# Group 2's weights issued after V has landed, and V and the first probabilities split ahead of the keys in group 0

## The chip, the cores and the metric

The kernel runs on the 8 cores of one Trainium2 chip, one batch row on each core and nothing exchanged between them. The time is the device time of the slowest core, in microseconds (us). Each core has TensorE (PE in the rows; PEld is its weight load), VectorE (DVE), ScalarE (ACT), GpSimd (POOL) and SyncE (SP), each with an instruction stream of its own that works in order; semaphores join them. Transfers issued by SP and POOL run on the core's 16 DMA engines.

## The reference

For each batch row x of 128 tokens by 512: a first attention behind an adapter matrix, added to x; a second attention whose keys and values come from a paged cache of 512 positions and from the 128 new tokens, in 8 key groups of 4 query heads with 128 channels; and a feed-forward layer with low-rank factors, added again.

```python
x = x + attn(cond(x, weight, adapter_ids), wq, wk, wv, wo)
# cond2, for each of 8 groups of 4 query heads:
q = rope(rmsnorm(x @ Wq)); k = rope(rmsnorm(x @ Wk)); v = x @ Wv
k_all = concat([k_cache[block_table], k]); v_all = concat([v_cache[block_table], v])
probs = softmax(where(valid, q @ k_all.T * SCALE, -1e30))
o = probs @ v_all                     # all groups side by side, then @ Wo
x = x + ffn(o @ Wo, gate, kernel, bias, lora_A, lora_B, lora_A_shared, lora_B_shared)
```

## The kernel before

Each engine has a program written out by hand, in the order in which it runs. A first phase computes the adapter, the first attention and x1; then come the 8 groups of the second attention (`first_group`, six times `middle_group`, `last_group`), each overlapping the projections of the next group with its own softmax and products, and then the feed-forward layer.

For precision, an operand of the second attention is split into a high part (rounded to the fast matmul type, names ending in `_h`) and a low part (the rest, `_l`), and a product takes three matmuls: high by high, and the two mixed ones. Most high parts are made by ScalarE and most low parts by VectorE; of a group's projection weights (`w_raw`, 4 chunks of 128 x 768) VectorE and ScalarE make the high parts (`split_weight`, L573 and L961) and GpSimd the low parts (L363). V's high part is ScalarE's (`v_high`, L955), its low part GpSimd's (`split_v`, L400).

Group 0 on TensorE: scores (`scores2`), the projection of group 1 (`proj`), the transposes of the probabilities of chunks 0 to 2 (`p2T`, L1372), those of group 1's cached keys (`cached_kT`, L1318) and of x1 (`x1_back`). Then the products with V, one per chunk of 128 keys (`pv`, L1409), with the transposes of chunks 3 and 4 and two small matmuls between them that sum the low-rank factor B (`factor_b_sum`, L1242), and then the transposes of group 1's queries (`q2T`, L1298) and key (`new_kT`), with which group 1 begins. `pv(0, 0)` waits for VectorE's rotation of group 1's key (`rope_k`, L620 and L621) and low part of its new V (`new_v_low`, L577), whose PSUM bank it overwrites, for V's low part, and for the first chunk of probabilities (`pT2_high`, L975, and for the third matmul `pT2_low`, L680). `factor_b_sum` waits for the low part of group 1's cached keys (`cached_kT_low`, L651), whose PSUM bank it overwrites; `cached_kT_high` (L935) makes their high part.

On GpSimd the first low part of group 2's weights is followed by the sum of group 1's rotated key (L395), the small steps of the norms (`newton`) and the sum of its rotated queries (`rope_q`, L390), for which `q2T` waits.

V comes by four indirect gathers of GpSimd, 512 KB each, issued (L321) when the gathered keys have landed; all four raise one semaphore, `ld_v`. The other loads are SP's, in its order; the weights of group 2 (L270) come after the low-rank factor B and ahead of output weights, shared factors, bias, FFN kernel and the weights of group 3. They wait for the first projection (`pe_q_first`), whose weights they overwrite, and for a step of the first norms (`po_nr_x`).

Of the kernel before, what the change touches and what calls it, by code (L numbers as in the profile page):

```python
# [16 lines left out]
C = D // P  # L17
# [53 lines left out]
def build_program(nc, I, out):  # L71
    ctx = ExitStack()
    with ctx:
# [3 lines left out]
        def f32(ap):  # L77
            return ap.bitcast(F32)
# [98 lines left out]
        def ev(name):  # L177
            if name not in sem_of:
                sem_of[name] = ctx.enter_context(nc.semaphore(name))
            return sem_of[name]  # L180

        def since(e, name, n):
            if n >= 1:
                e.wait_ge(ev(name), n)
# [20 lines left out]
        def head_cols(g):  # L205
            return slice(HD2 * g, HD2 * (g + 1))
# [6 lines left out]
        def pool_lows(g, chunks=C):  # L213

            return C * (g - 1) + chunks
# [47 lines left out]
        def sync_program(e):  # L263
            def load_weight(g):

                if g == 2:
                    e.wait_ge(ev("pe_q_first"), 2)
                if g > 2:
                    e.wait_ge(ev("lo_w"), pool_lows(g - 2))
                e.dma_start(w_raw[g % 2][:, :, :], I["w_qkv2"][g, :, :, :]).then_inc(ev(f"ld_w{g % 2}"), 16)  # L270

            def load_output_weight(g):

                since(e, "pe_wo2", g - 1)
                e.dma_start(wo2_w[g % 2][:, :, :], I["w_o2"][g, :, :, :]).then_inc(ev(f"ld_wo2_{g % 2}"), 16)

            e.dma_start(ids[:, :], I["ids"]).then_inc(ev("ld_ids"), 16)
            e.dma_start(xT[:, :, :], I["x_t"]).then_inc(ev("ld_xT"), 16)
            e.dma_start(smalls[:, :], I["smalls"]).then_inc(ev("ld_smalls"), 16)
            e.dma_start(consts[:, :], I["consts"]).then_inc(ev("ld_consts"), 16)  # L280

            e.wait_ge(ev("ld_lw1"), 16)
            for c in range(C):
                e.dma_start(wa[:, c, :], I["w_qkv1"][:, c, :]).then_inc(ev(f"ld_wa{c}"), 16)
            e.dma_start(la[:, :, :], I["lora_a"]).then_inc(ev("ld_la"), 16)
            load_weight(1)
            e.dma_start(wo1[:, :, :], I["w_o1"]).then_inc(ev("ld_wo1"), 16)
            load_weight(0)
            e.wait_ge(ev("ld_k"), 16 * C)
            e.dma_start(lb[:, :, :], I["lora_b"]).then_inc(ev("ld_lb"), 16)  # L290

            e.wait_ge(ev("po_nr_x"), 2)
            load_weight(2)
            load_output_weight(0)
            e.dma_start(a_eff[:, :, RANK:], I["a_shared"]).then_inc(ev("ld_ffn"), 16)
            e.dma_start(b_eff[RANK:2 * RANK, :], I["b_shared"]).then_inc(ev("ld_ffn"), 16)
            e.dma_start(b_eff[2 * RANK:, :], I["bias"]).then_inc(ev("ld_ffn"), 16)
            e.wait_ge(ev("pe_factor_b"), 1)
            e.dma_start(kern[:, :, :], I["ffn_kernel"]).then_inc(ev("ld_ffn"), 16)
            for i in range(GROUPS):  # L300
                if i + 3 < GROUPS:
                    load_weight(i + 3)
                if i + 1 < GROUPS:
                    load_output_weight(i + 1)
            for half in range(2):
                cols = slice(D // 2 * half, D // 2 * (half + 1))
                e.wait_ge(ev("dv_y"), half + 1)
                e.dma_start(out[:, cols], y[:, cols]).then_inc(ev("st_y"), 16)
            e.wait_ge(ev("st_y"), 32)
# [135 lines left out]
        def vector_program(e):  # L445
# [170 lines left out]
            def rope_k(i):  # L616
                k = b5[:, 0:HD2].rearrange("p (a d) -> p a d", a=2)
                t = [tabs[:, 2 + part, :].rearrange("p (a d) -> p a d", a=2) for part in range(2)]
                e.wait_ge(ev("ac_vn"), i + 1)
                e.tensor_tensor(qk[:, R2, :, :], k, t[0], ALU.mult).then_inc(ev("dv_k_rope"), 1)  # L620
                e.tensor_tensor(qk_sin[:, R2, :, :], k[:, ::-1, :], t[1], ALU.mult).then_inc(ev("dv_k_rope"), 1)  # L621
# [26 lines left out]
            def cached_kT_low(i):  # L648
                e.wait_ge(ev("ac_kt"), i + 1)
                since(e, "pe_s2", R2 * i)  # L650
                e.tensor_tensor(KT_l[:, 0:CACHED], b0, f32(KT_h[:, 0:CACHED]), ALU.subtract)\  # L651
                    .then_inc(ev("dv_kt"), 1)
# [23 lines left out]
            def pT2_low(i, c):  # L676
                n = KC * i + c
                hi, lo = pT2_parts(i, c)
                e.wait_ge(ev("ac_pt"), n + 1)
                e.tensor_tensor(lo, pT2_bank(i, c), f32(hi), ALU.subtract)\  # L680
                    .then_inc(ev("dv_pt"), 1)
# [51 lines left out]
            def first_group():  # L733
                probabilities(0)
                split_weight(2, 0)
                cached_kT_low(1)
                pT2_low(0, 0)
                new_v_low(1)
                rope_k(1)
                pT2_low(0, 1)  # L740

                rope_q(1)
                pT2_low(0, 2)
                pT2_low(0, 3)
                scale_k(1)
                pT2_low(0, 4)
                split_weight(2, 2)
                q2T_low(1)
                new_kT_low(1)
# [83 lines left out]
        def scalar_program(e):  # L833
# [108 lines left out]
            def q2T_high_first(part):  # L942
                cols = slice(QC // 2 * part, QC // 2 * (part + 1))
                e.wait_ge(ev("pe_tq_first"), part + 1)
                e.activation(QT_h[:, cols], (b1, b7)[part][:, cols], ACT.Copy).then_inc(ev("ac_qt_first"), 1)
# [6 lines left out]
            def v_high(i):  # L952
                e.wait_ge(ev("ld_v"), 16 * C)
                since(e, "pe_pv", KC * i - 1)
                e.activation(V_h[:, :, :], v_raw[:, :, head_cols(i)], ACT.Copy).then_inc(ev("ac_vh"), 1)  # L955
# [14 lines left out]
            def pT2_high(i, c):  # L970
                n = KC * i + c
                e.wait_ge(ev("pe_pt"), n + 1)
                if not own_place(i, c):
                    since(e, "pe_pv", n - 2)
                e.activation(pT2_parts(i, c)[0], pT2_bank(i, c), ACT.Copy).then_inc(ev("ac_pt"), 1)  # L975
# [25 lines left out]
            def first_group():  # L1001
                for h in range(R2):
                    exp2(0, h)
                q_squares(1)
                k_squares(1)
                v_high(0)
                cached_kT_high(1)
                pT2_high(0, 0)
                log_mean(1)
                rstd_guess(1)  # L1010
                pT2_high(0, 1)
                pT2_high(0, 2)
                pT2_high(0, 3)
                pT2_high(0, 4)
                factor_b_sum_out()
                x1_out()
                q2T_high(1)
                new_kT_high(1)
                split_weight(2, 1)
                split_weight(2, 3)  # L1020
# [60 lines left out]
            rstd_guess(0, QUERIES)  # L1081
            new_kT_high(0)
            q2T_high_first(1)
            first_group()
            for i in range(1, GROUPS - 1):
                middle_group(i)
# [6 lines left out]
        def tensor_program(e):  # L1093
# [144 lines left out]
            def factor_b_sum(half):  # L1238
                cols = slice(D // 2 * half, D // 2 * (half + 1))
                e.wait_ge(ev("dv_factor_b"), 1)  # L1240
                e.wait_ge(ev("dv_kt"), 2)
                e.matmul(b0[0:RANK, cols], rank_of_row, factor_parts[:, cols], start=True, stop=True)\  # L1242
                    .then_inc(ev("pe_factor_b_sum"), 1)
# [238 lines left out]
            def first_group():  # L1482

                for half in range(2):
                    for h in range(2):
                        scores2(0, h, (half,))
                q2T_first(1)

                proj(1, 0, range(C // 2))
                scores2(0, 2)  # L1490
                scores2(0, 3)
                proj(1, 0, range(C // 2, C))
                proj(1, 1)

                for heads in ((0, 1), (2, 3)):
                    for c in range(PT_PLACES):
                        p2T(0, c, heads)
                cached_kT(1)

                x1_back()  # L1500
                factor_b_sum(0)
                pv(0, 0)
                p2T(0, 3)
                pv(0, 1)
                p2T(0, 4)
                factor_b_sum(1)
                pv(0, 2)
                pv(0, 3)
                q2T(1)
                new_kT(1)  # L1510
                pv(0, 4)
# [160 lines left out]
```

## Time and profile before

| | before |
|---|---|
| time, median of 3 runs | 205.38 us (204.33 to 205.57) |
| time of the profiled execution | 205.92 us |
| its span on the slowest core (core 6) | 204.1 us |
| spans of the 8 cores | 199.8 to 204.1 us |
| busy share of PE / DVE / ACT / POOL on core 6 | 95% / 71% / 58% / 54% |
| mean DMA rate on core 6 | 163 GB/s |

The span runs from the first to the last instruction of a core; the time of an execution lies a little above its longest span. In the rows below, a time at the start of a row is from the span's start; "idle before" stands in brackets at the row's end, with what ended it. Buffer numbers are left out of names, so `wg_h` stands for the high parts of both weight buffers, and `bank` and `pair` for PSUM banks.

### The profile page before, as it was taken

The numbers are of one execution on the slowest core, as the hardware profiler recorded it, in microseconds if no ns is written. First come the engines' busy times: TensorE is split into PE (matmuls) and PEld (weight loads), VectorE is DVE, ScalarE is ACT, GpSimd is POOL, SyncE is SP. The second block draws the span as 40 slices with busy tenths as digits, with TensorE's granted clock in tenths as the row PEclk, the third lists the DMA queues.
The fourth block names the chain that finished last, engine by engine and source line by source line (L and its number), as shares of the span: only waits on it lengthen the run. The fifth ranks groups of instructions, "written<-read, shape, count | busy, mean of one in ns | idle before, by whom it ended". The sixth has DMA issues, their size and how long they took to land.

```text
span 204.1 us, 3576 instructions; the slowest of 8 cores (199.8 to 204.1 us)
## 1 busy us (share of the span) xinstructions
PE 193.2 (95%) x1121; PEld 155.0 (76%) x1121; DVE 144.9 (71%) x386; ACT 117.5 (58%) x351; POOL 109.8 (54%) x131
## 2 busy tenths in 40 slices
PE   7589999999975999999999999999999999999994
PEld 6479554797874688688689868868986886877993
DVE  1710698319949489878898799889879987777441
ACT  2220899216572589647846765784676579574400
POOL 4601536966017582894599089459908945570000
PEclk9979999999997899999999999999999999999999
DMA  5799999739999938246252614715001400500001
GB/s 105 154 220 333 334 321 335 273 121 279 315 350 300 354 165 301 41 177 207 101 206 42 270 31 175 246 69 206 3 0 32 173 0 3 207 0 2 3 0 51
DMA packets 6388, 33.19 MB, mean 163 GB/s; under 512 B 1345, under 2 KB 1857, under 8 KB 3810
## 3 DMA queue, kind: packets, MB, share of 16 engines
q1 hardware_dynamic: 4898, 27.72, 40.3%
q0 software_dynamic: 1472, 5.24, 8.9%
q8 instruction: 9, 0.15, 0.3%
q14 instruction: 9, 0.07, 0.1%
HBM read 32.70 MB, written 0.26 MB: 162 GB/s over the span
## 4 chain that ended last, share of the span: by engine, by line
PE 76%; DMA 13%; ACT 5%; DVE 2%; issue 2%; POOL 1%; SPq 0%; ACTq 0%
PE bank L1409 12%; PE pair L1425 10%; DMA w_raw<-in_w_qkv 6%; PE bank L1372 5%; ACT p L863 5%; PE pair L1357 4%; DMA wa<-in_w_qkv 4%; PE pair L1353 4%; PE pair L1354 4%; PE pair L1372 3%; PE bank L1281 3%; PE bank L1282 3%; PE bank L1285 3%; DMA lw<-in_adapters,rows 2%; PE bank L1203 2%; PE pair L1453 2%
## 5 line engine op out<-in xcount | busy, mean ns | idle before, releaser
L363 POOL TENSOR_TENSOR wg_l<-w_raw,wg_h 128x768 fp32r<-128x768 f32 x24 | 43.9, 1863 | 3.8 <-DVE wg_h L573 2.9
L967 ACT ACTIVATE prob<-prob,stats 128x640 f32<-128x640 f32 x32 | 26.6, 832 | 11.6 <-DVE stats L661 11.6
L661 DVE CUSTOM_DVE_ANT_0 prob<-pair,key_mask,stats 128x640 f32<-128x640 f32 x32 | 28.0, 877 | 5.8 <-PE pair L1357 5.8
L390 POOL TENSOR_TENSOR qk<-qk,qk_sin 128x512 f32<-128x512 f32 x7 | 9.0, 1279 | 28.1 <-DVE qk_sin L589 28.0
L1425 PE MATMUL pair<-wo_w,OT 128*128 128x512 f32 x48 | 21.6, 592 | 0.0
L1353 PE MATMUL pair<-KT_h,QT_h 128*128 128x320 f32 x64 | 20.4, 319 | 0.0
L975 ACT ACTIVATE PT_h<-bank 128x512 fp32r<-128x512 f32 x26 | 15.4, 598 | 8.6 <-PE bank L1372 8.6
L1357 PE MATMUL pair<-KT_h,QT_l 128*128 128x320 f32 x64 | 19.9, 310 | 0.1
L1354 PE MATMUL pair<-KT_l,QT_h 128*128 128x320 f32 x64 | 19.8, 309 | 0.0
L680 DVE TENSOR_TENSOR PT_l<-bank,PT_h 128x512 fp32r<-128x512 f32 x26 | 17.3, 680 | 2.6 <-ACT PT_h L975 2.6
L400 POOL TENSOR_TENSOR V_l<-v_raw,V_h 128x512 fp32r<-128x512 f32 x8 | 11.7, 1461 | 13.2 <-ACT V_h L955 13.2
L673 DVE TENSOR_SCALAR prob<-prob,stats 128x640 f32<-128x640 f32 (+2 forms) x33 | 17.9, 564 | 0.3
L1372 PE MATMUL bank<-consts,prob 128*128 128x128 f32 x104 | 15.9, 279 | 0.1
L1425 PEld LDWEIGHTS pair<-wo_w,OT 128*128 128x128 f32 x48 | 8.7, 190 | 8.6 <-issue 8.6
L1372 PEld LDWEIGHTS bank<-consts,prob 128*128 128x128 f32 x104 | 12.9, 145 | 1.9 <-issue 0.7
L1409 PE MATMUL bank<-PT_h,V_h 128*128 128x512 f32 x28 | 13.3, 477 | 0.5 <-DVE qk_sin L621 0.5
L1353 PEld LDWEIGHTS pair<-KT_h,QT_h 128*128 128x128 f32 x64 | 12.0, 188 | 1.4 <-issue 0.4
L863 ACT ACTIVATE p<-p,nm 128x128 f32<-128x128 f32 x32 | 12.4, 389 | 0.6 <-DVE nm L519 0.6
L1354 PEld LDWEIGHTS pair<-KT_l,QT_h 128*128 128x128 f32 x64 | 12.0, 188 | 0.8 <-issue 0.2
L1357 PEld LDWEIGHTS pair<-KT_h,QT_l 128*128 128x128 f32 x64 | 12.0, 188 | 0.4 <-DVE QT_l L635 0.4
L1409 PE MATMUL bank<-PT_l,V_h 128*128 128x512 f32 x28 | 11.6, 413 | 0.0
L1409 PE MATMUL bank<-PT_h,V_l 128*128 128x512 f32 x28 | 11.5, 412 | 0.0
(227 smaller groups left out, 512.8 us busy)
## 6 DMA issues: line engine op xcount, KB each, us to landing
w_raw<-in_w_qkv SPq DMA_DIRECT2D x8, 1536.0 KB, 9.0
wo_w<-in_w_o SPq DMA_DIRECT2D x8, 1024.0 KB, 4.8
wa<-in_w_qkv SPq DMA_DIRECT2D x4, 384.0 KB, 7.6
la<-in_lora_a SPq DMA_DIRECT2D x1, 1024.0 KB, 11.4
wo<-in_w_o SPq DMA_DIRECT2D x1, 1024.0 KB, 20.4
kern<-in_lora_b SPq DMA_DIRECT2D x1, 1024.0 KB, 6.8
kern<-in_ffn_kernel SPq DMA_DIRECT2D x1, 1024.0 KB
xT<-in_x_t SPq DMA_DIRECT2D x1, 256.0 KB, 3.4
```

The lines of the kernel that those rows point to most:

```text
L363: e.tensor_tensor(lo, raw, f32(hi), ALU.subtract).then_inc(ev("lo_w"), 1)
L661: e.tensor_tensor_reduce(out=prob[:, h, :].rearrange("p (a k) -> p a k", a=2), in0=pair[h % 2][:, :, 0:KEYS // 2], in1=key_mask[:, :].rear ...
L673: e.tensor_scalar(out=prob[:, h, keys], in0=prob[:, h, keys], scalar1=inv2[:, h:h + 1], scalar2=None, op0=ALU.mult).then_inc(ev("dv_norm"), 1)
L680: e.tensor_tensor(lo, pT2_bank(i, c), f32(hi), ALU.subtract)\
L863: e.activation(p1[n % 3][:, j, :], p1[n % 3][:, j, :], ACT.Exp, bias=nm1[n % 3][:, j:j + 1], scale=-1.0, accum_out=sum1[:, r, h:h + 1]).th ...
L967: e.activation(prob[:, h, :], prob[:, h, :], ACT.Exp, bias=nm2[:, h:h + 1], scale=-1.0, accum_out=sum2[:, h:h + 1]).then_inc(ev("ac_exp2"), 1)
L1353: e.matmul(o, QT_h[:, hc], KT_h[:, ks2], start=True, stop=False)
L1354: e.matmul(o, QT_h[:, hc], KT_l[:, ks2], start=False, stop=False)
L1357: last = e.matmul(o, QT_l[:, hc], KT_h[:, ks2], start=False, stop=True)
L1372: last = e.transpose(t[:, P * h:P * (h + 1)], prob[:, h, P * c:P * (c + 1)], ident)
L1409: last = e.matmul(b5, v, p, start=(c == 0 and m == 0), stop=(c == KC - 1 and m == 2))
L1425: last = e.matmul(wo2_bank(i), OT[:, P * h:P * (h + 1)], wo2_w[i % 2][:, h, :], start=(h == 0), stop=(h == R2 - 1))
```

## The change

On SP, one wait is added: group 2's weights, and with them everything that SP issues later, are issued only when all four gathers of V have landed. On ScalarE, V's high part moves ahead of group 0's exponentials, and the first chunk of probabilities ahead of group 1's cached keys. On VectorE, the low part of the new V and the key's rotation move ahead of the first chunk of probabilities, and that ahead of the cached keys. On TensorE the first factor sum moves behind the first product with V and the transposes of chunk 3. No instruction is added or removed but the wait.

```diff
@@ sync_program
             e.wait_ge(ev("ld_k"), 16 * C)
             e.dma_start(lb[:, :, :], I["lora_b"]).then_inc(ev("ld_lb"), 16)
 
+            e.wait_ge(ev("ld_v"), 16 * C)
             e.wait_ge(ev("po_nr_x"), 2)
             load_weight(2)
             load_output_weight(0)
@@ vector_program, first_group
                 probabilities(0)
                 split_weight(2, 0)
-                cached_kT_low(1)
-                pT2_low(0, 0)
                 new_v_low(1)
                 rope_k(1)
+                pT2_low(0, 0)
+                cached_kT_low(1)
                 pT2_low(0, 1)
@@ scalar_program, first_group
                     exp2(0, h)
                 q_squares(1)
                 k_squares(1)
-                v_high(0)
+                pT2_high(0, 0)
                 cached_kT_high(1)
-                pT2_high(0, 0)
                 log_mean(1)
@@ scalar_program, ahead of first_group()
             new_kT_high(0)
             q2T_high_first(1)
+            v_high(0)
             first_group()
@@ tensor_program, first_group
                 x1_back()
-                factor_b_sum(0)
                 pv(0, 0)
                 p2T(0, 3)
+                factor_b_sum(0)
                 pv(0, 1)
```

ScalarE's order, from the end of the first phase to the first probabilities of group 0. Before (L967 are group 0's four exponentials, L893, L912 and L915 the squares of group 1's queries and key and the high part of its new V):

```order
L950 ACTIVATE KT_h<-bank 128x128
L945 ACTIVATE QT_h<-bank 128x256
L967 ACTIVATE prob,stats<-prob,stats 128x640 x4
L893 ACTIVATE sq_junk,stats<-bank 128x128 x4
L912 ACTIVATE sq_junk,stats<-bank 128x128
L915 ACTIVATE VN_h<-bank 128x128
L955 ACTIVATE V_h<-v_raw 128x512
L935 ACTIVATE KT_h<-pair 128x512
L975 ACTIVATE PT_h<-bank 128x512
```

And after the change, where the added wait makes each later line number one higher:

```order
L951 ACTIVATE KT_h<-bank 128x128
L946 ACTIVATE QT_h<-bank 128x256
L956 ACTIVATE V_h<-v_raw 128x512
L968 ACTIVATE prob,stats<-prob,stats 128x640 x4
L894 ACTIVATE sq_junk,stats<-bank 128x128 x4
L913 ACTIVATE sq_junk,stats<-bank 128x128
L916 ACTIVATE VN_h<-bank 128x128
L976 ACTIVATE PT_h<-bank 128x512
L936 ACTIVATE KT_h<-pair 128x512
```

V's high part has moved over the four exponentials and the squares, and the first chunk of probabilities (`PT_h`) over the cached keys (`KT_h`).

VectorE's order behind group 0's last norm (L673). Before:

```order
L673 TENSOR_SCALAR prob<-prob,stats 128x640
L573 CAST wg_h<-w_raw 128x768
L651 TENSOR_TENSOR KT_l<-pair,KT_h 128x512
L680 TENSOR_TENSOR PT_l<-bank,PT_h 128x512
L577 TENSOR_TENSOR VN_l<-bank,VN_h 128x128
L620 TENSOR_TENSOR qk<-bank,tabs 128x128
L621 TENSOR_TENSOR qk_sin<-bank,tabs 128x128
L680 TENSOR_TENSOR PT_l<-bank,PT_h 128x512
```

And after the change:

```order
L674 TENSOR_SCALAR prob<-prob,stats 128x640
L574 CAST wg_h<-w_raw 128x768
L578 TENSOR_TENSOR VN_l<-bank,VN_h 128x128
L621 TENSOR_TENSOR qk<-bank,tabs 128x128
L622 TENSOR_TENSOR qk_sin<-bank,tabs 128x128
L681 TENSOR_TENSOR PT_l<-bank,PT_h 128x512
L652 TENSOR_TENSOR KT_l<-pair,KT_h 128x512
L681 TENSOR_TENSOR PT_l<-bank,PT_h 128x512
```

The split of group 2's weights (`wg_h`) keeps its place; the new V and the two rotations have moved over the cached keys and the first chunk of probabilities, and those two have changed places.

## Rows read from the trace of the kernel before

**Rows 1.** Spans and granted clock of the cores: the three slowest.

```profile
core 1: 202.5 us, clock 0.982
...
core 3: 202.8 us, clock 0.991
...
core 6: 204.1 us, clock 0.983
```

**Rows 2.** Chain that ended last, core 6: start us, us, what.

```profile
49.12 11.43 DMA w_raw<-in_w_qkv
...
64.02 1.55 PE bank L1409 x3
```

**Rows 3.** Timeline of VectorE, core 6: start us, us, engine, line, operation, tiles.

```profile
57.50 0.55 DVE L673 TENSOR_SCALAR prob<-prob,stats 128x640 f32<-128x640 f32 x1
60.58 1.59 DVE L573 CAST wg_h<-w_raw 128x768 fp32r<-128x768 f32 x1 [2.52 <-DMA w_raw<-in_w_qkv]
...
63.29 0.28 DVE L577 TENSOR_TENSOR VN_l<-bank,VN_h 128x128 fp32r<-128x128 f32 x1
```

**Rows 4.** Timeline of TensorE, core 6.

```profile
62.92 0.59 PE L1242 MATMUL pair<-x,consts 128*32 128x256 f32 x2 [2.77 <-DVE KT_l L651]
64.02 0.70 PE L1409 MATMUL bank<-PT_h,V_h 128*128 128x512 f32 x1 [0.51 <-DVE qk_sin L621]
...
70.11 0.60 PE L1298 MATMUL pair<-consts,qk 128*128 128x128 f32 x4
```

**Rows 5.** Timeline of ScalarE, core 6.

```profile
52.76 0.83 ACT L967 ACTIVATE prob<-prob,stats 128x640 f32<-128x640 f32 x1 [0.38 <-DVE stats L661]
...
59.78 0.63 ACT L955 ACTIVATE V_h<-v_raw 128x512 fp32r<-128x512 f32 x1 [1.17 <-DMA v_raw<-in_v_rows,rows]
```

**Rows 6.** Timelines of VectorE and of TensorE, core 7.

```profile
57.22 0.56 DVE L573 CAST wg_h<-w_raw 128x768 fp32r<-128x768 f32 x1 [0.21 <-DMA w_raw<-in_w_qkv]
59.31 0.69 DVE L651 TENSOR_TENSOR KT_l<-pair,KT_h 128x512 fp32r<-128x512 f32 x1 [1.53 <-ACT KT_h L935]
...
61.25 0.50 PE L1409 MATMUL bank<-PT_h,V_h 128*128 128x512 f32 x1 [0.51 <-DVE qk_sin L621]
...
65.77 0.60 PE L1298 MATMUL pair<-consts,qk 128*128 128x128 f32 x4
```

**Rows 7.** Timelines of VectorE and of TensorE, core 3.

```profile
61.34 0.56 DVE L573 CAST wg_h<-w_raw 128x768 fp32r<-128x768 f32 x1 [2.44 <-DMA w_raw<-in_w_qkv]
...
68.75 0.60 PE L1298 MATMUL pair<-consts,qk 128*128 128x128 f32 x4
```

**Rows 8.** Last gather of V and landing of all four, cores 6, 3, 7.

```profile
45.76 0.95 POOL L321 DMA_INDIRECT v_raw<-in_v_rows,rows  x1 [0.31 <-issue]
DMA to landing us min/median/max: 8.6/9.5/14.0
...
46.14 0.95 POOL L321 DMA_INDIRECT v_raw<-in_v_rows,rows  x1 [0.27 <-issue]
DMA to landing us min/median/max: 9.2/9.5/15.0
...
44.16 0.95 POOL L321 DMA_INDIRECT v_raw<-in_v_rows,rows  x1 [0.27 <-issue]
DMA to landing us min/median/max: 5.8/7.0/7.5
```

**Rows 9.** Landing of the eight groups' weights, tile w_raw, core 6.

```profile
DMA to landing us min/median/max: 6.0/9.0/26.1
```

**Rows 10.** Timeline of GpSimd, core 6.

```profile
60.49 1.26 POOL L400 TENSOR_TENSOR V_l<-v_raw,V_h 128x512 fp32r<-128x512 f32 x1 [9.50 <-ACT V_h L955]
62.25 1.81 POOL L363 TENSOR_TENSOR wg_l<-w_raw,wg_h 128x768 fp32r<-128x768 f32 x1 [0.49 <-DVE wg_h L573]
...
66.32 1.28 POOL L390 TENSOR_TENSOR qk<-qk,qk_sin 128x512 f32<-128x512 f32 x1
```

**Rows 11.** Windows of 1 us, core 6: busy us by engine, granted clock, DMA share, GB/s.

```profile
65.00:66.00 1.00, 1.00 (x5) 0.80 (x4) 1.00 (x3) 0.00 (x0) 0.68 (x4) 0.50 1.07 365
```

## The prediction

> **What bounds the kernel now.** Read the spans of the cores first [rows 1]: they lie between 202.5 and 204.1 us on the three slowest cores, and the time is that of the slowest, core 6. Then its chain of waits [rows 2]: at 49.12 SP issues group 2's weights (w2 below), the chain waits 11.43 us for them, and the first product with V starts at 64.02. Three engines show why a load for a later group stands in the way. On DVE [rows 3] the last probabilities of group 0 end at 57.50 + 0.55 = 58.05; next in line is the first split of w2, which starts at 60.58, 2.52 us later, and everything that TensorE waits for is queued behind it: the key's low half, the probabilities' low half, the new V and its rotation from 63.29 on. TensorE idles 2.77 us and once more 0.51 us [rows 4]. ScalarE waits 1.17 us for V too [rows 5].
>
> That is core 6. Core 7 is the case without the wait [rows 6]: its split starts at 57.22, and DVE then idles 1.53 us for the keys' high half from ScalarE. There w2 is not the limit. So the present cost of w2 is a matter of the late cores.
>
> A mark makes the sum easy: T, the start of the four transposes of group 1's queries (L1298). It is at 70.11 on core 6 [rows 4] and at 68.75 on core 3 [rows 7]; their spans end 133.99 and 134.05 us later [rows 1]. After T the two cores run alike, so a gain before T is a gain at the end. The profiled execution took 205.92 us, 1.82 over its slowest span, and is 0.54 above the median of the runs shown (205.38); the sum is made against 205.92.
>
> **SP's new wait.** w2 and the seven transfers behind it on SP are issued only when all four gathers of V have landed. Before, w2 went out while V was under way. The gathers on core 6 landed 8.6 to 14.0 us after issue, median 9.5, the last one issued at 45.76; on core 3 9.2 to 15.0, median 9.5, the last issued at 46.14 [rows 8]. With w2 off the wires I take the median for the last one: V at 55.3 and 55.6. The maximum (59.8 and 61.1, as traced with w2 beside it) is the upper bound. The wait is never empty: even on core 7 V lands at 44.16 + 7.5 = 51.66 [rows 8].
>
> Then w2 itself. A group's weights take from 6.0 us after issue (median 9.0) [rows 9]; on core 7 w2 landed 57.22 - 51.66 = 5.56 us after V, though there it was queued already. After the change it starts from nothing and has a megabyte queued behind it. I take 6.6, near the 6.0, with 6.0 and 9.0 as bounds. So w2 lands, and its split starts, at S = 55.3 + 6.6 = 61.9 on core 6 and 62.2 on core 3, against 60.58 and 61.34 [rows 3, 7]. **w2 comes later than now on both, by 1.3 and 0.9 us.** The gain has to come from what is queued behind the split.
>
> Of the other transfers held back, the shared low-rank factors, the FFN kernel and the bias are wanted only at the kernel's end. The output weights of group 0 and the weights of group 3 are wanted after T, more than 7 us past S; if they were late, group 1 would wait.
>
> **The order behind the split.** Now: split, keys low, probabilities low, new V low, two rotations, product. After: split, new V low, two rotations, product. From new V's start to the product took 64.02 - 63.29 = 0.73 [rows 2, 3], the split 0.56 where GpSimd was idle [rows 6]; on core 6 it took 1.59 because GpSimd was splitting V at that moment (60.49 to 61.75) [rows 3, 10], and after the change V is split long before. So the product starts at S + 1.3, not S + 3.44. The product needs its low half a little later, and the keys' low half is now wanted only by the small factor sum (L1242), which TensorE then does between products instead of ahead of them: 0.3 of the 0.59 us for two [rows 4].
>
> From the first product to T the undisturbed core 7 needs 65.77 - 61.25 = 4.52 [rows 6]; with the 0.3 this gives T = S + 6.1. GpSimd gives the same: after the split come w2's low half, the key's sum, the norms and the query's rotation, 62.25 to 67.60 without a gap [rows 10], 5.35 us; 0.56 + 0.08 + 5.35 + 0.1 = 6.1. Two chains of one length: neither can be beaten by the other's gain. Core 6 now takes 70.11 - 60.58 = 9.53 over this, core 3 7.41.
>
> **ScalarE's V in front.** V's high half moves ahead of group 0's four exponentials, and ScalarE works in order. Its first exponential ran at 52.76 [rows 5]; now it waits for V and the split of 0.63: 55.3 + 0.63 = 55.9, 3.1 us late on core 6. The maxima, norms and the last probability on DVE follow: 58.05 + 3.1 = 61.2. That is the price of the change, and its cover is S at 61.9: 0.7 us are left. If GpSimd's split of V slows one of DVE's copies as it did w2's (1.59 for 0.56), the cover is gone and 0.3 us more is lost; below that it is nothing. Without w2's lateness this stall would cost its whole 3.1 us.
>
> **Sum.** Core 6: T = 61.9 + 6.1 = 68.0, 2.1 earlier, end 202.0. Core 3: T = 62.2 + 6.1 = 68.3, 0.4 earlier, end 202.4. Core 1 stands at 202.5 [rows 1] even with no gain of its own. The slowest goes from 204.1 to 202.5: 205.92 - 1.6 = **204.3 us**. With the bounds of w2: 6.0 brings S on core 6 to 61.3, where DVE's probabilities (61.2) are about to bind, and core 3's end to 201.7, so 203.5 if core 1 follows; 9.0 gives T = 70.7 on core 3, end 204.8, time 206.6. V as late as traced gives core 3 S = 67.7, T = 73.8, end 207.9, time 209.7.
>
> **Rivals.** *The start-up shows.* The wait between V's last byte and w2's first is new, and nothing of w2's start hides behind V any more. Midway between the bounds, 7.5 us, core 3 has S = 63.1, T = 69.2, end 203.3: 205.1 us. For it: 5.56 on core 7 was with w2 queued. Against: the 6.0 is a whole load from issue. The Trainium skill (DMA: Bandwidth & Descriptors, "Rules for kernel authors") advises issuing a DMA early so that its fixed cost overlaps, and puts that cost at about 2.0 us in "Anatomy of one DMA"; an estimate by that page is 5.56 + 2.0 = 7.6 and 205.2 us, and it speaks against this change. No row here shows the fixed part alone.
>
> *Slower: w2 lands as a median load.* The place is SP's wait: w2 shares the wires with the transfers issued right behind it and takes 9.0 us after V: 206.6. It decides from S = 204.1 - 134.05 - 6.1 = 63.95 on core 3, that is 8.3 us after V; above that the change loses. For it: 9.0 is the median of all eight loads. Against: the long ones among them were queued behind others. Its worst form is V itself as late as traced, 209.7.
>
> *TensorE's clock.* ScalarE's stall opens a new gap on TensorE, ahead of the transposes of the probabilities, about as long as the 2.77 us after which core 6 was granted 0.50, the 1.2 GHz level, from 64 on [rows 11]. The price is core 6's own: 70.11 - 64.02 = 6.09 against 4.52 on core 7, 1.6 us. On core 3 it makes 204.0, time 205.8: no change. For it: the gap; against: two short gaps with work between them take the place of one.
>
> *More gain.* The late cores are late by their gathers; in a run in which these land as on core 7 (7.5), S falls to 60.2 on core 3, T to 66.3 and its end to 200.4; with cores 1 and 6 alike the time is 202.2, and 203.0 is about midway between this and the lower bound of the sum.
>
> **How the numbers follow.** Forecast (203.5 to 205.0): 0.41. More gain: 0.17, of which 0.14 past 1%. Start-up: 0.12. Clock: 0.12. Median load alone: 0.07. Median load together with the clock's gap, 206.6 + 1.6 = 208.2: 0.05. V as late as traced: 0.06. A measurement of this kernel can tell about 1% from no change, 2.05 us on 205.38. So slower is 0.05 + 0.06 = 0.11, faster 0.14, same 0.75. The range takes in the start-up, the clock and the median load, from 203.0 to 206.7; it leaves out about 0.07 below and 0.11 above.
>
> **What would show it.** In the profile after: SP issues w2 right behind V's landing; ScalarE idles for V ahead of its first exponential of group 0, 2 to 3 us on late cores; w2's split on DVE starts 6 to 7.5 us after V's landing and takes 0.55; TensorE's first product with V starts 1.3 us behind that split's start, ahead of the factor sum; T is 6.1 behind S. Wrong would be: a split that starts at once because DVE's probabilities ended after w2 landed (ScalarE's stall binds), w2 more than 8.3 us after V, or a low clock between 58 and 68 us.

## The result, and the profile after

| | before | after |
|---|---|---|
| time, median | 205.29 us of 4 runs (204.33 to 205.57) | 207.62 us of 4 runs (206.81 to 209.29) |
| ratio, with its 95% interval | | 1.0122 [1.0076, 1.0168] |
| time of the profiled execution | 205.92 us | 209.29 us |
| its span on the slowest core | 204.1 us (core 6) | 207.5 us (core 5) |

The change makes the kernel slower by 1.2%, 3.3 us above the 204.3 of the prediction and above the range. One kernel below, which holds the later transfers back, had one die at a lower clock in all its runs at first, so its time is left out and the kernel was run again.

The spans of the cores after the change answer to [rows 1]:

```profile
core 0: 206.0 us, clock 0.983
core 1: 200.8 us, clock 1.000
core 2: 199.6 us, clock 0.991
core 3: 205.3 us, clock 0.991
core 4: 201.8 us, clock 0.992
core 5: 207.5 us, clock 0.982
core 6: 198.1 us, clock 1.000
core 7: 203.3 us, clock 0.992
```

Read them two by two: in each of the pairs 0 and 1, 2 and 3, 4 and 5, 6 and 7 one core is 5 to 6 us longer than the other. The chain of waits of core 5 (start us, us, what) answers to [rows 2]:

```profile
46.56 10.25 DMA v_raw<-in_v_rows,rows
56.83 8.58 DMA w_raw<-in_w_qkv
66.64 1.39 PE bank L1410 x3
```

V's last gather and w2, which ran beside each other before, now stand one behind the other, and w2 takes 8.58 us by itself. The timelines of SyncE's issues, ScalarE, VectorE and TensorE on core 5 answer to [rows 3, 4, 5]:

```profile
56.83 0.33 SPq L270 DMA_DIRECT2D w_raw<-in_w_qkv  x1
...
56.83 0.63 ACT L956 ACTIVATE V_h<-v_raw 128x512 fp32r<-128x512 f32 x1 [2.99 <-DMA v_raw<-in_v_rows,rows]
57.37 0.82 ACT L968 ACTIVATE prob<-prob,stats 128x640 f32<-128x640 f32 x1
...
62.17 0.55 DVE L674 TENSOR_SCALAR prob<-prob,stats 128x640 f32<-128x640 f32 x1
65.43 0.56 DVE L574 CAST wg_h<-w_raw 128x768 fp32r<-128x768 f32 x1 [2.71 <-DMA w_raw<-in_w_qkv]
65.90 0.28 DVE L578 TENSOR_TENSOR VN_l<-bank,VN_h 128x128 fp32r<-128x128 f32 x1
...
66.64 0.50 PE L1410 MATMUL bank<-PT_h,V_h 128*128 128x512 f32 x1 [2.22 <-DVE qk_sin L622]
...
73.47 0.60 PE L1299 MATMUL pair<-consts,qk 128*128 128x128 f32 x4
```

ScalarE waits 2.99 us for V ahead of its first exponential; VectorE still finishes the probabilities and then idles 2.71 us for w2; TensorE idles 2.22 us for the rotated key. T is 73.47, and the end again 134.0 behind it. The same place on core 4, the other core of this pair:

```profile
54.41 0.33 SPq L270 DMA_DIRECT2D w_raw<-in_w_qkv  x1
...
60.98 0.56 DVE L574 CAST wg_h<-w_raw 128x768 fp32r<-128x768 f32 x1 [0.67 <-DMA w_raw<-in_w_qkv]
...
62.18 0.50 PE L1410 MATMUL bank<-PT_h,V_h 128*128 128x512 f32 x1 [0.18 <-DVE qk_sin L622]
...
63.65 0.62 PE L1243 MATMUL pair<-x,consts 128*32 128x256 f32 x2
64.20 0.50 PE L1410 MATMUL bank<-PT_h,V_h 128*128 128x512 f32 x1
...
67.59 0.60 PE L1299 MATMUL pair<-consts,qk 128*128 128x128 f32 x4
```

Here w2 lands 6.57 us after its issue, where core 5 needs 8.60. Over all eight cores S minus the issue is 6.40, 6.45, 6.57 and 6.41 us (cores 1, 2, 4, 6) and 8.64, 8.59, 8.60 and 8.48 us (cores 0, 3, 5, 7): two values with nothing between, one of each in every pair. The windows of cores 2 and 3 (busy us by engine, granted clock, DMA share, GB/s) show one part of what differs:

```profile
core 2: us, PE busy (x) PEld busy (x) DVE busy (x) ACT busy (x) POOL busy (x), PEclk, DMA share, GB/s
58.00:60.00 2.00, 1.68 (x15) 1.41 (x14) 1.45 (x6) 1.74 (x9) 0.58 (x1) 1.00 0.98 414
...
core 3: us, PE busy (x) PEld busy (x) DVE busy (x) ACT busy (x) POOL busy (x), PEclk, DMA share, GB/s
58.00:60.00 2.00, 0.89 (x6) 0.73 (x7) 1.84 (x7) 2.00 (x9) 0.00 (x0) 1.00 0.95 301
```

In this window both cores have their DMA engines busy (0.98 and 0.95), but one moves 414 GB/s and the other 301. The other part comes ahead of it. Core 4 issues w2 at 54.41 and is quick, core 7 issues it at 54.02 and is slow; both from 54 to 56 us:

```profile
core 4: us, PE busy (x) PEld busy (x) DVE busy (x) ACT busy (x) POOL busy (x), PEclk, DMA share, GB/s
54.00:56.00 2.00, 2.00 (x15) 1.88 (x14) 0.97 (x4) 1.58 (x4) 0.87 (x1) 1.00 0.30 49
...
core 7: us, PE busy (x) PEld busy (x) DVE busy (x) ACT busy (x) POOL busy (x), PEclk, DMA share, GB/s
54.00:56.00 2.00, 2.00 (x12) 1.62 (x11) 2.00 (x7) 1.72 (x5) 0.93 (x1) 1.00 0.00 0
```

Core 4 is moving bytes, core 7 none at all. In windows of 0.1 us counted from each core's issue, the first bytes move after 0.9 to 1.0 us on cores 1, 2, 4 and 6, and after 2.1 to 2.4 us on cores 0, 3, 5 and 7. So of the 2.1 us between the two groups 1.1 us or more is a later start, and the rest a slower flow.

And TensorE's clock on core 5:

```profile
66.00:67.00 1.00, 0.36 (x2) 0.30 (x2) 1.00 (x4) 0.01 (x1) 0.93 (x1) 1.00 0.94 272
67.00:68.00 1.00, 1.00 (x4) 0.58 (x3) 1.00 (x3) 0.00 (x0) 1.00 (x2) 0.51 0.79 206
68.00:69.00 1.00, 1.00 (x6) 0.66 (x5) 1.00 (x3) 0.08 (x1) 0.76 (x4) 0.50 0.93 261
```

Right behind the idle 2.22 us the granted clock is at 0.50, the 1.2 GHz level, as it was on core 6 before [rows 11]. It also falls there on cores 0 and 3, behind 2.26 and 2.20 us. T minus S is 8.14, 8.11 and 8.04 us on these three and 6.61 or 6.62 on the other five.

### The profile page after: what moved, and what is told of

Read it like the earlier page. It is cut to its first block, busy times and chain, and to the rows that moved or that the text cites. A ratio compares the mean times of both kernels' runs of the same rounds, so it can differ in the third digit from the quotient of the medians.

```text
span 207.5 us, 3576 instructions; the slowest of 8 cores (198.1 to 207.5 us)
## 1 busy us (share of the span) xinstructions
PE 194.0 (94%) x1121; PEld 154.5 (74%) x1121; DVE 145.0 (70%) x386; ACT 117.5 (57%) x351; POOL 109.9 (53%) x131
## 4 chain that ended last, share of the span: by engine, by line
PE 71%; DMA 15%; ACT 5%; POOL 5%; DVE 1%; issue 1%; DVEq 0%; ACTq 0%
PE bank L1410 12%; PE pair L1426 10%; PE bank L1373 5%; DMA v_raw<-in_v_rows,rows 5%; ACT p L864 5%; DMA w_raw<-in_w_qkv 4%; PE pair L1358 4%; PE pair L1354 4%; PE pair L1355 4%; DMA wa<-in_w_qkv 3%; PE pair L1373 3%; PE bank L1282 3%; PE bank L1283 3%; PE bank L1286 3%; PE pair L1142 2%; DMA lw<-in_adapters,rows 2%
```

## The experiments

Two theories. **W**: the time is set by w2, which is only issued when V has landed and then lands late on half of the cores. **E**: it is set by ScalarE's exponentials, which now stand behind V. Ratios are against the kernel before on the same chip, with the 95% interval, as recorded; they lie near the quotient of the medians shown, but are not that quotient. They do not carry from chip to chip: one kernel below has 0.9748 on one chip and 0.9921 on another.

**The added wait alone, in the kernel before.**

```diff
@@ sync_program
+            e.wait_ge(ev("ld_v"), 16 * C)
             e.wait_ge(ev("po_nr_x"), 2)
             load_weight(2)
```

> The kernel before with the added wait alone. Theory W (w2, group 2's weights, lands 6.4 us after V on one half of the cores and 8.5 on the other, and VectorE's queue waits for it): as slow as the change or slower, since the old order puts more between the split and the first product: 207.5 to 209 us, VectorE idle 4 us or more ahead of the split on late cores. Theory E (ScalarE's exponentials behind V's split cost the time): no exponential waits here, so 204.5 to 205.5.

208.16 us, ratio 1.0129 [1.0060, 1.0197]: as slow as the whole change. Cores 0 and 1, issue of w2 and first split:

```profile
56.29 0.33 SPq L270 DMA_DIRECT2D w_raw<-in_w_qkv  x1
...
64.89 0.56 DVE L574 CAST wg_h<-w_raw 128x768 fp32r<-128x768 f32 x1 [6.32 <-DMA w_raw<-in_w_qkv]
...
53.60 0.33 SPq L270 DMA_DIRECT2D w_raw<-in_w_qkv  x1
...
60.20 0.56 DVE L574 CAST wg_h<-w_raw 128x768 fp32r<-128x768 f32 x1 [2.56 <-DMA w_raw<-in_w_qkv]
```

8.60 and 6.60 us from issue to split. ScalarE's exponentials do not wait for V here, and the whole loss is there all the same. W holds; E isn't needed.

**The new orders without the wait.** The change without its line on SP.

> The change without the added wait; w2 goes out as before. Theory W: w2 lands early again, and the time falls to 205.5 or below if V lands by 56; but V has w2 beside it again, as late as 59 to 61 on late cores before, and the exponentials wait for it. Theory E: 207 to 210, the slowest core being one whose first exponential of group 0 starts 5 us or more late.

204.21 to 212.53 us in four runs, three of them above 208, too scattered for a ratio. On core 6 V's high part waits for V and w2's split for nothing:

```profile
59.35 0.63 ACT L955 ACTIVATE V_h<-v_raw 128x512 fp32r<-128x512 f32 x1 [7.76 <-DMA v_raw<-in_v_rows,rows]
...
65.12 0.55 DVE L573 CAST wg_h<-w_raw 128x768 fp32r<-128x768 f32 x1
```

In this profile w2 is beside V on the wires again, V comes as late as before, and E binds. Whether the orders alone gain or lose stays open; that E acts in the change doesn't follow either.

**The change with V's high part back behind the exponentials.**

```diff
@@ scalar_program, first_group
                 k_squares(1)
+                v_high(0)
                 pT2_high(0, 0)
@@ ahead of first_group()
-            v_high(0)
             first_group()
```

> The change with V's high half back in its old place on ScalarE, behind group 0's exponentials; the wait and the rest of the order stay. Theory W: w2's landing still sets the first product on the late cores, 8.5 us after V: within 1 us of the change, 207 to 208. Theory E: 2 to 3 us faster than the change, 204.5 to 205.5.

207.60 us, 1.0109 [1.0068, 1.0149]: the same as the change. The exponentials no longer wait for V, and core 0 waits all the longer for w2:

```profile
62.58 0.56 DVE L574 CAST wg_h<-w_raw 128x768 fp32r<-128x768 f32 x1 [4.65 <-DMA w_raw<-in_w_qkv]
...
63.79 0.80 PE L1410 MATMUL bank<-PT_h,V_h 128*128 128x512 f32 x1 [3.76 <-DVE qk_sin L622]
```

E falls as the cause. What ScalarE loses ahead of V is covered by w2's lateness: w2 still takes 8.34 us on core 0. The longer gap of TensorE is followed by a longer stretch at the low clock here (T minus S is 9.34 us on core 0, 8.14 in the change), so the equal times alone would not show it; VectorE's wait for w2 in both kernels does (2.75 us on core 0 in the change, 4.65 here).

**The change once more, and with the later transfers held back until w2 has landed.** The edit of the second:

```diff
@@ sync_program
             load_weight(2)
+            e.wait_ge(ev("ld_w0"), 32)
             load_output_weight(0)
```

> The change as it is, on one chip with the other runs of this set: 1.0 to 1.5% over the kernel before, w2 landing in two groups of cores, 6.4 and 8.5 us after its issue.

> The change, and the seven transfers behind w2 are issued only when w2 has landed. If these transfers, a core's own or those of its neighbours, are what makes w2 take 8.5 us on half of the cores: w2 lands 6.4 us after V on all, the low clock goes with the shorter wait, and the time falls by 2 to 3.5 us to 204 to 205.5. If w2 is slow for another reason: no change, 207 to 208.

> The change with the transfers behind w2 held until w2 has landed, again, since the first time one die was disturbed in every execution. Theory: w2 lands 6.3 to 7.5 us after its issue on every core, no low clock behind the gap, and the time is 1.5 to 3 us below the change, 0 to 0.5% below the kernel before. Rival (w2 slow for another reason): 1.0 to 1.5% above the kernel before.

On one chip (before: 205.37) the change takes 207.03 us, 1.0120 [1.0049, 1.0190], and with the rest held back 204.76, 0.9976 [0.9940, 1.0013]. The loss is gone, and no clock falls behind a wait for w2: T minus S is 6.60 to 6.62 us on seven cores and 7.23 on core 6, whose clock falls behind the gap that V's wait makes. Cores 3 and 2 with the rest held back:

```profile
53.18 0.33 SPq L270 DMA_DIRECT2D w_raw<-in_w_qkv  x1
...
59.45 0.56 DVE L575 CAST wg_h<-w_raw 128x768 fp32r<-128x768 f32 x1 [0.37 <-DMA w_raw<-in_w_qkv]
...
54.54 0.33 SPq L270 DMA_DIRECT2D w_raw<-in_w_qkv  x1
...
62.03 0.56 DVE L575 CAST wg_h<-w_raw 128x768 fp32r<-128x768 f32 x1 [1.61 <-DMA w_raw<-in_w_qkv]
```

The profiles of the five kernels whose w2 and later transfers go out right behind V sort the 40 cores. Times are from each core's own start (whether the cores of a pair start together, the trace doesn't tell); "first" is the core of a pair that issues w2 at the earlier of these times.

| S minus the issue of w2, us | first of its pair | second |
|---|---|---|
| the change | 6.40 to 6.57 | 8.48 to 8.64 |
| the change once more | 6.22 to 7.22 | 8.30 to 8.80 |
| the wait alone | 6.34 to 7.09 | 8.05 to 8.60 |
| V's high part back | 6.32 to 6.87 | 7.51 to 8.67 |
| extra products (below) | 6.43 to 6.87 | 8.43 to 9.20 |
| rest held back, on the chip of 205.37 | 6.12 to 6.40 | 7.11 to 7.49 |

In all 20 pairs of the first five kernels it is the second that waits; in the change once more only 0.07 us lie between the issues of cores 0 and 1 (54.77 and 54.84), which need 7.21 and 8.35. Lateness as such is not it: in the change core 4 issues at 54.41 and is quick, core 7 at 54.02 and is slow. Nor is it a core's own queue alone, since the first ones of the change have the same seven transfers right behind w2 and are hardly slower than with the rest held back (6.40 to 6.57 against 6.12 to 6.40). What is left is the other core of the pair, whose w2 and later transfers are under way by then.

Holding everybody's later transfers back takes some 1.2 us off the second ones (8.30 to 8.80 against 7.11 to 7.49 on one chip). What it leaves is the later start: with the rest held back the first bytes still move 1.8 to 2.3 us after the issue on the second cores and 0.9 to 1.0 on the first, and both then reach some 400 GB/s. (In the five profiles of the upper rows it is 0.9 to 1.0 on all first cores and 1.3 to 2.6 on the second, but for core 7 with the wait alone, which starts after 0.9 to 1.0 and still needs 8.07.) So the later transfers cost the slower flow; why a second core starts later stays open. That the neighbour does either is read from the order in the pairs, the GB/s and the first bytes; no run loads one core of a pair alone.

The Trainium skill (HBM Reference, "Specifications (TRN2)") says that the two cores of a pair share one memory domain of about 716 GB/s, some 358 for each when both stream; the 414 and 301 GB/s above make 715, and the fullest 2 us of the other pairs 715 to 760, each core in its own time. That is near the sum, but not in equal shares, and it bears on the slower flow, not on the later start.

**The change with w2's first chunk as a transfer of its own.**

```diff
@@ sync_program, load_weight, for group 2
-                e.dma_start(w_raw[g % 2][:, :, :], I["w_qkv2"][g, :, :, :]).then_inc(ev(f"ld_w{g % 2}"), 16)
+                e.dma_start(w_raw[0][:, 0, :], I["w_qkv2"][2, :, 0, :]).then_inc(ev("ld_w_first"), 16)
+                e.dma_start(w_raw[0][:, 1:, :], I["w_qkv2"][2, :, 1:, :]).then_inc(ev("ld_w0"), 16)
```

VectorE's first split waits for that chunk alone.

> The change, and of w2 the first chunk, which alone VectorE's first split needs, is a transfer of its own with its own semaphore, ahead of the other three. Theory W (what hangs on w2's landing behind V): the split starts 3 to 5 us after V instead of 6.4 to 8.6, so VectorE's probabilities, behind ScalarE's wait for V, bind at about V + 6; the late cores gain 2.5 us and the low clock's 1.4 with it: 203.5 to 204.5. If the landing of w2 is not what counts: 207 to 208.

207.32 us, 0.9896 [0.9799, 0.9993] on a chip whose kernel before took 208.54. On all cores the first split now waits for nothing and starts 5.8 us behind V's split, as on core 4:

```profile
57.28 0.63 ACT L963 ACTIVATE V_h<-v_raw 128x512 fp32r<-128x512 f32 x1 [4.11 <-DMA v_raw<-in_v_rows,rows]
...
63.07 0.55 DVE L581 CAST wg_h<-w_raw 128x768 fp32r<-128x768 f32 x1
```

With w2 out of the way the exponentials behind V bind at once. W's wait is removed, E's takes its place, and the clock falls on cores 0, 4 and 6 behind the gap that V's wait makes. The expected 203.5 to 204.5 did not come; the kernel before also takes 3 us more on this chip than in the result.

**The change with w2's first splits moved behind group 1's queries, then also with V's high part back, then also without the wait.** The first edit (on VectorE; GpSimd's low part likewise); the second adds that of V's high part above, the third takes the wait on SP out.

```diff
@@ vector_program, first_group
                 probabilities(0)
-                split_weight(2, 0)
                 new_v_low(1)
...
                 rope_q(1)
...
+                split_weight(2, 0)
```

> The change, and the first split of w2 (VectorE's high half and GpSimd's low half) is moved behind group 1's queries, where the second stands; nothing of group 0 waits for w2 any more. Theory W: the mark T (transposes of group 1's queries) comes 12 us after V's landing instead of 15 to 16.6; 203.5 to 205. What is left is ScalarE's wait for V. If something else sets the slowest core: 206.5 to 208.

207.04 us, 0.9950 [0.9913, 0.9987], on the same chip as the one before it. Nothing of the path waits for w2; on core 2 the whole of it waits for V, at its exponentials, 3.12 us.

> As the run with w2's split moved behind group 1's queries, and V's high half back behind group 0's exponentials. If, with w2 out of the way, ScalarE's wait for V is what binds (its first exponential 3 us late on late cores): 1.5 to 3 us faster than that run, 202 to 203.5, below the kernel before. If V's own landing sets the first product in either place: the same as that run within 0.7 us.

> The run with w2's split moved and V's high half back, again, beside the change on the same chip: 1 to 2.5% faster than the kernel before, T 14.1 to 14.3 us after group 0's first maximum on every core.

203.93 us, 0.9748 [0.9687, 0.9809], beside the 207.04; and on the other chip 203.70, 0.9921 [0.9880, 0.9963], beside the 207.03 of the change. On this second chip, core 2, its slowest:

```profile
54.35 0.88 DVE L660 CUSTOM_DVE_ANT_0 prob<-pair,key_mask,stats 128x640 f32<-128x640 f32 x1
67.95 1.02 DVE L572 CAST wg_h<-w_raw 128x768 fp32r<-128x768 f32 x2
...
63.41 0.47 PE L1408 MATMUL bank<-PT_h,V_h 128*128 128x512 f32 x1 [0.75 <-POOL V_l L401]
...
68.65 0.60 PE L1297 MATMUL pair<-consts,qk 128*128 128x128 f32 x4
```

From group 0's first maximum (54.35) to T it takes 14.30 us, and 14.13 to 14.16 on the other seven cores; before it was 15.0 on the five undisturbed cores and 18.3 on core 6, and after the change 14.1 to 20.2. No engine of any core waits for the landing of V or of w2 in this stretch. On this chip it is below both kernels; against the kernel before its interval ends below 1 on both chips, though the gain here is less than 1%.

> As the run with w2's first split moved behind group 1's queries and V's high half back, but without SP's added wait. If the wait does its own work, V landing within 10.5 us of its last issue instead of up to 15: without it ScalarE waits for V behind its exponentials on one or two cores, T comes 15 to 18 us after group 0's first maximum there instead of 14.1, and the time is 1 to 3 us longer. If the wait is of no use once w2 is out of the way: the same within 0.7 us.

203.95 us, 0.9944 [0.9907, 0.9980]. Its interval overlaps the one with the wait: once w2 is wanted late, the wait is worth nothing that can be told here.

**The change with eight extra products in TensorE's gap, whose result nothing reads.**

```diff
@@ tensor_program, first_group
                 x1_back()
+                for _ in range(8):
+                    e.matmul(b1, xT_h[:, 0, :], wg_h[1][:, 0, 0:QC], start=True, stop=True)
                 pv(0, 0)
```

> The change, and eight matmuls into a free PSUM bank, whose result nobody reads, stand in TensorE's gap ahead of the first product with V (1.9 us of the 2.2 us it idles on late cores). If the granted clock of 0.50 behind this gap costs 1.4 us on the slowest cores: they keep 1.00 and the time falls by 1 to 1.5 us, to 206 to 206.7; early cores lose up to 1.9 us, which does not show. If the low clock is not on the path: 207.5 to 208, no gain.

208.21 us, 1.0021 [0.9981, 1.0061], on the chip of 208.54. Core 7, the slowest:

```profile
64.15 2.08 PE L1503 MATMUL pair<-wg_h,xT_h 128*128 128x512 f32 x8
67.21 0.50 PE L1410 MATMUL bank<-PT_h,V_h 128*128 128x512 f32 x1 [0.98 <-DVE qk_sin L622]
```

On cores 3, 5 and 7, where w2 came 8.4 to 9.2 us after its issue, the clock stays up and T minus S is 6.61 to 6.63, as on undisturbed cores. So 1.4 us of 8.04 is the clock's. On the whole it is no gain over the kernel before; the change itself was not run on this chip, so what the extra products gain over it isn't shown. On the cores that wait less, they are in the way of the first product with V (2.39 to 2.84 us behind S on cores 1, 2 and 4, where it is 1.21 without them), and on cores 0 and 6 the clock falls already at 61 to 62 us, behind the gap that V's wait makes.

## Why the prediction was wrong

**The failed step is "I take 6.6, near the 6.0"** for w2 behind V. It held for one core of each pair (6.40 to 6.57) and failed for the other (8.48 to 8.64), and the time is that of the slowest core. The step treated w2's transfer as a matter of its own core; the runs show a second load time, on the core of the pair that issues later: its bytes start to move 2.1 to 2.4 us after the issue instead of 0.9 to 1.0, and then flow more slowly. The slower flow goes when the later transfers are held back; the cause of the later start stays open. The sign followed: the prediction's own deciding point was 8.3 us after V. Where the later transfers are held back, w2 comes 6.1 to 7.5 us after its issue, and the time is 204.76 against the forecast 204.3, on a chip where the kernel before takes 205.37.

**The rivals.** "Median load together with the clock's gap", 208.2 us with a chance of 0.05, is what happened: 207.62 with both mechanisms in the trace. Its reason, the transfers "right behind it", holds in part: on a first core of a pair they do next to nothing, and on a second its own and its neighbour's were only held back together. "The start-up shows", 205.1 us with 0.12, saw that a start would come into view, but put it on every core; on the first ones it is inside the 6.4 to 6.6 us. The Trainium skill (DMA: Bandwidth & Descriptors, "Rules for kernel authors") advises an early issue. The prediction's estimate from that page, 7.6 us after V, lies between the two values that the trace shows and is neither; only the direction was right.

**Clock.** Argued against with "two short gaps with work between them take the place of one". The two gaps came (1.56 us ahead of the transposes of the probabilities on core 5 and 2.22 ahead of the product), and the clock fell behind the second all the same. That second gap is 2.20 to 2.26 us on three cores, and the price is 1.4 us (8.04 against 6.61), near the 1.6 of the rival.

**T minus S.** 6.1 was forecast, 6.61 measured at the full clock. Of the product's way to T, 4.82 was forecast and 5.41 measured on core 4 (62.18 to 67.59). The row "x2" of L1242 in [rows 4] is one factor sum, not two, so the sum that moved behind the product costs 0.55 and not 0.3; another 0.3 us lies in the first product's low half and the transposes behind it. The product itself started 1.21 us behind S, where 1.3 was forecast, and the split took 0.56 as forecast.

**V.** 55.3 and 55.6 were forecast for late cores; in the profiled execution the three slowest have it at 55.23, 54.58 and 56.83, in the second profile of the change the slowest at 54.84.

**The sum redone for core 5**, against T = 68.3 of the forecast: V 1.2 later (56.83 for 55.6), w2 2.0 more (8.60 for 6.6), the product 0.1 sooner, its way to T 0.6 more, and 1.4 for the clock: 5.1, and T = 73.47 is 5.2 later. The profiled time stands 5.0 above the forecast. A run nearer the median lacks V's 1.2: the second profile of the change (207.21 us) has V at 54.84, w2 8.35 later and T minus S at 8.17 on its slowest core.

**ScalarE's V in front.** The stall was forecast at 3.1 us and covered by w2's lateness. It is 2.99 on core 5 and covered: VectorE idles 2.71 us behind the probabilities. The hidden price is the one forecast too: once nothing waits for w2, putting V's high part back takes 3.1 us off (207.04 to 203.93).

**Order behind the split.** It was to give the gain. It gave none that can be told: with the wait alone the ratio is 1.0129, with the new orders beside it 1.0122, and their intervals overlap. T minus S is 8.0 to 8.9 us on the four second cores with the wait alone, and 8.0 to 8.1 on the three slowest of the change: the product starts 1.2 us sooner behind S, and the factor sum, and the low clock over all of its way to T, take that back.

## What to carry to other kernels

A wait that orders two transfers puts the whole load of the second on the path behind it, and its time has to be taken for the slower core of a pair, the one that issues later, not for a core alone. First ask whether the operation that wants the data late can itself be moved: here moving w2's split behind the queries (and leaving V's where it was) gave the lowest times (203.70 us on one chip, against 204.76 with the later transfers held back). And a stall that is covered by another should be priced as if it weren't, since the cure of the first uncovers it.

## What was not expected of the hardware

- One core of each pair is slow. Its first bytes move 2.1 to 2.4 us after the issue, the other core's after 0.9 to 1.0; and with both cores' DMA engines 95% busy or more, one moves 414 GB/s and the other 301. In some pairs 1 us or less lies between the issues.
- The gap's length alone does not foretell the clock. Behind 2.20 to 2.26 us it fell on three cores of the change. In the second profile of the change core 3 idled 2.42 us and kept the full clock:

```profile
64.48 0.50 PE L1410 MATMUL bank<-PT_h,V_h 128*128 128x512 f32 x1 [2.42 <-DVE qk_sin L622]
...
69.88 0.60 PE L1299 MATMUL pair<-consts,qk 128*128 128x128 f32 x4
```

From the product to T it took 5.40 us, as on an undisturbed core; core 1 there, behind 1.97 us, had the low clock from 65.6 on and took 6.96. What decides between them stays open.
